# One statistics instruction for two tiles, and roots by a third-order and one Newton step, in the last stage of a two-layer pair kernel

**Profile.** How to read it: one execution, slowest core, us unless ns; L and a number is a source line. 1 busy time by engine, 2 the same in 40 slices (tenths; PEclk the granted TensorE clock), 3 DMA queues, 4 the chain that set the end, 5 groups by cost and what they waited for, 6 DMA issues and landing times. The chain is left out here.

```text
span 1202.0 us, 18810 instructions; the slowest of 8 cores (1188.3 to 1202.0 us)
## 1 busy us (share of the span) xinstructions
PE 979.5 (81%) x5114; PEld 715.0 (59%) x5114; DVE 867.8 (72%) x2138; ACT 773.7 (64%) x1651; POOL 726.4 (60%) x774
## 2 busy tenths in 40 slices
PE   4899999989899898999989975555655649989982
PEld 2788987767677676777767742222222227767761
DVE  6888889999999999999999831111111136999997
ACT  1677778889898898988989951222222214666665
POOL 3677656777787777877778742222222235577774
PEclk8999999999999999999999989889899879999997
DMA  8476667888887888878888769999999977255522
GB/s 278 125 202 183 185 194 220 247 257 244 264 249 240 251 238 277 246 246 251 238 279 253 215 215 327 323 316 328 315 321 318 316 226 259 79 210 209 179 86 105
DMA packets 85142, 285.93 MB, mean 238 GB/s; under 512 B 9264, under 2 KB 34352, under 8 KB 75952
## 3 DMA queue, kind: packets, MB, share of 16 engines
q1 hardware_dynamic: 85040, 284.73, 77.0%
HBM read 180.88 MB, written 103.81 MB: 237 GB/s over the span
## 5 line engine op out<-in xcount | busy, mean ns | idle before, releaser
L616 POOL TENSOR_TENSOR gated_b<-linear,gate 128x512 f32<-128x512 f32 x192 | 247.8, 1291 | 124.0 <-ACT linear L559 120.3
L847 PE MATMUL ps_x<-incoming,a_turned 128*48 128x384 f32 x768 | 158.2, 554 | 107.6 <-DMA incoming<-b_scratch 107.5
L599 POOL TENSOR_TENSOR zn<-incoming,rstd 128x384 f32<-128x384 f32 x252 | 205.1, 829 | 40.9 <-DVE rstd L439 40.9
L415 DVE BATCH_NORM_STATS2 stats<-incoming 128x6 f32<-128x256 f32 x576 | 224.4, 424 | 2.3 <-DMA incoming<-z_all 2.3
L446 DVE TENSOR_TENSOR zt_low<-ps_zt,zt_high 128x512 fp32r<-128x512 f32 x288 | 196.8, 684 | 34.1 <-ACT zt_high L547 33.8
L553 ACT ACTIVATE gate<-ps_gate,bgb_col 128x512 f32<-128x512 f32 x267 | 185.8, 696 | 37.4 <-PE ps_gate L670 30.9
L798 DVE TENSOR_TENSOR raw_weights<-ps_x,raw_weights 112x384 f32<-112x384 f32 x64 | 35.7, 558 | 225.8 <-ACT x_square L813 225.8
L823 POOL TENSOR_TENSOR square_sum<-square_sum,x_square 112x384 f32<-112x384 f32 x64 | 63.8, 997 | 200.0 <-ACT x_square L813 199.6
L547 ACT ACTIVATE zt_high<-ps_zt 128x512 fp32r<-128x512 f32 x288 | 173.6, 603 | 15.9 <-PE ps_zt L662 14.4
L847 PEld LDWEIGHTS ps_x<-incoming,a_turned 128*48 128x48 f32 x768 | 58.9, 135 | 206.6 <-issue 198.1
L662 PE MATMUL ps_zt<-identity,zn 128*128 128x128 f32 x1152 | 173.2, 273 | 7.9 <-POOL zn L610 7.9
(11 more groups left out here) (155 smaller groups left out, 1964.6 us busy)
## 6 DMA issues: line engine op xcount, KB each, us to landing
incoming<-z_all SPq DMA_DIRECT2D x144, 512.0 KB, 8.9
b_scratch<-gated_b SPq DMA_DIRECT2D x71, 1024.0 KB, 6.4
incoming<-b_scratch SPq DMA_DIRECT2D x122, 576.0 KB, 13.3
gate_scratch<-own_gates SPq DMA_DIRECT2D x36, 256.0 KB, 3.1
x_scratch<-x_out SPq DMA_DIRECT2D x128, 72.0 KB, 10.4
fxt<-x_scratch SPq DMA_DIRECT2D x12, 768.0 KB, 7.3
fgate<-gate_scratch SPq DMA_DIRECT2D x12, 768.0 KB, 8.8
fz<-z_rows SPq DMA_DIRECT2D x12, 768.0 KB, 9.7
```

Source lines behind the costliest of these rows:

```text
L415: dve.bn_stats(stats[s % STATS_RING][:, ((g % STATS_G) * GT + t) // 2, :], z_tiles(g)[:, t:t + 2].rearrange("p t c -> p c t")).then_inc(me ...
L599: pool.tensor_tensor(zn[g % zn_ring][:, NORM_ACT:GT], z_tiles(g)[:, NORM_ACT:GT], scale, ALU.mult)\
L616: pool.tensor_tensor(to, linear[of_pool(g) % linear_slots][:], gate[g % gate_slots][:], ALU.mult)\
L847: last = pe.matmul(ps_x[m % x_ring][e * HALF_P:e * HALF_P + R, 0:L], at[:, n, d], b_raw[d % B_RING][:, n * L:(n + 1) * L], start=n == 0, s ...
```

**Starting point.**

| What | Before |
| --- | --- |
| Median of three executions | 1199.14 us (1197.65 to 1199.33) |
| The profiled execution: its time, and the span on its slowest core | 1203.9 us, span 1202.0 us |
| Spans of the eight cores | 1188.3 to 1202.0 us |
| VectorE / TensorE busy, 1050 to 1150 us | 93.82 / 90.87 us of 100 |
| Granted TensorE clock, 1050 to 1150 us | 1.00 |
| VectorE `mixed` (L1171) starts, one round of six rows | 1104.85, 1107.93, 1111.45, 1115.20, 1120.17, 1124.86, then 1128.84 us |
| GpSimd row operations L1279, L1289, L1297, 1057.51 to 1153.46 us | 1000, 996 and 996 ns each |
| Last batch of factors: first small instruction, and the start of the last | 1184.51 and 1190.11 us |

**Computes.**

```python
# layer 0
z_n = layernorm(z)
a = linear(z_n, Wa) * sigmoid(linear(z_n, Wga));  b = linear(z_n, Wb) * sigmoid(linear(z_n, Wgb))
x = layernorm(einsum('bijd,bjkd->bikd', a, b))
y = z + linear(x, Wo) * sigmoid(linear(z_n, Wgo))
# layer 1, pair = y
left  = y @ W_left + b_left + y @ W_eq + b_eq
right_sum = sum(y @ W_right + b_right, axis=2)          # over a row of 384 tokens
out = (left * right_sum * sigmoid(y @ W_gate + b_gate)) @ W_out + b_out
return layernorm(out + y)                               # over 128 channels, eps 1e-5
```

**Patch.** The statistics instruction takes two tiles interleaved by channel (256 elements), so that its two halves are the two tiles' own means and sums of squares; `moments` falls away. Of two rows the even one issues one such instruction and the odd one two, where each row issued three of 128 elements. The inverse root takes seven instructions after the bit trick where it took nine: four of a third-order step and three of a Newton step. A batch has 10 small instructions in place of 17, and they begin behind the sixth row's measurement.

```diff
--- before.py
+++ after.py
@@ -78,7 +78,7 @@
 RSQRT_BITS = float(0x5F3759DF)
 NEWTON_STEPS = 3
 FACTOR_STEPS = 2 + 3 * NEWTON_STEPS
-MOMENT_STEPS = 5
+ROOT_STEPS = 7
 
 
 def wait(engine, semaphore, value):
@@ -87,18 +87,21 @@
         engine.wait_ge(semaphore, value)
 
 
-def moments(dve, stats, work, steps, base):
-
-    double_mean, total, square = work
-
-    dve.tensor_tensor(double_mean, stats[..., 1], stats[..., 4], ALU.subtract).then_inc(steps, 1)
-    dve.tensor_tensor(total, stats[..., 2], stats[..., 5], ALU.add).then_inc(steps, 1)
-    dve.wait_ge(steps, base + 1)
-    dve.scalar_tensor_tensor(square, double_mean, D / 4.0, double_mean, ALU.mult, ALU.mult)\
-        .then_inc(steps, 1)
-    dve.wait_ge(steps, base + 3)
-    dve.tensor_tensor(total, total, square, ALU.add).then_inc(steps, 1)
-    dve.tensor_tensor(double_mean, stats[..., 1], stats[..., 4], ALU.add).then_inc(steps, 1)
+def third_order(dve, term, root, variance, n):
+
+    if n == 0:
+        return dve.tensor_tensor(term, root, root, ALU.mult)
+    if n == 1:
+        return dve.tensor_tensor(term, term, variance, ALU.mult)
+    if n == 2:
+        return dve.scalar_tensor_tensor(term, term, -10.0 / 3.0, term, ALU.add, ALU.mult)
+    if n == 3:
+        return dve.scalar_tensor_tensor(root, term, 5.0, root, ALU.add, ALU.mult)
+    if n == 4:
+        return dve.tensor_tensor(term, root, root, ALU.mult)
+    if n == 5:
+        return dve.scalar_tensor_tensor(term, term, -27.0 / 1024.0, variance, ALU.mult, ALU.mult)
+    return dve.scalar_tensor_tensor(root, term, 9.0 / 16.0, root, ALU.add, ALU.mult)
 
 
 def bass_pair_layers(nc, z_all, z_rows, weights, columns, rows, out):
@@ -857,8 +860,7 @@
 
 def finish(nc, z_view, gate0_view, x_dram, x_sum, square_sum, out_view, const):
 
-    refine_steps = 2 + 3 * NEWTON_STEPS + 1
-    factor_ops = MOMENT_STEPS + refine_steps
+    factor_ops = 2 + ROOT_STEPS + 1
     y_ring = TO_SUM + 2
     x_factors_made = 6 + 3 * NEWTON_STEPS
 
@@ -880,8 +882,8 @@
         xt = sbs("fxt", [D, CR * L], CRING)
         s_sum = sbs("s_sum", [P, CT, D], CRING)
         result = sbs("result", [P, CT, D], CRING)
-        stats = sbs("fstats", [P, FT, 6], FRING)
-        work = [[sb(f"fwork{k}_{n}", [P, FT]) for n in range(3)] for k in range(FRING)]
+        stats = sbs("fstats", [P, FT // 2, 6], FRING)
+        variance, term = sb("fvariance", [P, FT]), sb("fterm", [P, FT])
         rstd = sbs("frstd", [P, FT], FRING)
         shift = sbs("fshift", [P, FT], FRING)
         proj = sbs("proj", [P, L], 2)
@@ -1125,32 +1127,23 @@
 
         @block.vector
         def _(dve):
-            def sum_moments(f):
-                dve.wait_ge(s_measured, (f + 1) * FR)
-
-                wait(dve, normal_ready, (f + 1 - FRING) * FR)
-                k = f % FRING
-                moments(dve, stats[k][:], [x[:] for x in work[k]], factor_steps, f * factor_ops)
-
             def refine(f, n):
                 k = f % FRING
-                double_mean, variance, term = work[k]
                 root = rstd[k]
-                dve.wait_ge(factor_steps, f * factor_ops + MOMENT_STEPS + n)
+                wait(dve, factor_steps, f * factor_ops + n)
                 if n == 0:
-                    done = dve.tensor_scalar(variance[:], variance[:], 1.0 / D, EPS, ALU.mult, ALU.add)
+                    dve.wait_ge(s_measured, (f + 1) * FR)
+                    done = dve.tensor_scalar(variance[:].rearrange("p (m t) -> p m t", t=2), stats[k][:, :, 2:6:3],
+                                             1.0 / D, EPS, ALU.mult, ALU.add)
                 elif n == 1:
+                    wait(dve, normal_ready, (f + 1 - FRING) * FR)
                     done = dve.tensor_scalar(root[:].bitcast(I32), variance[:].bitcast(I32), -0.5, RSQRT_BITS,
                                              ALU.mult, ALU.add)
-                elif n == refine_steps - 1:
-                    done = dve.scalar_tensor_tensor(shift[k][:], double_mean[:], -0.5, root[:],
-                                                    ALU.mult, ALU.mult)
-                elif (n - 2) % 3 == 0:
-                    done = dve.tensor_tensor(term[:], root[:], root[:], ALU.mult)
-                elif (n - 2) % 3 == 1:
-                    done = dve.scalar_tensor_tensor(term[:], term[:], -0.5, variance[:], ALU.mult, ALU.mult)
+                elif n == factor_ops - 1:
+                    done = dve.scalar_tensor_tensor(shift[k][:].rearrange("p (m t) -> p m t", t=2), stats[k][:, :, 1:6:3],
+                                                    -1.0, root[:].rearrange("p (m t) -> p m t", t=2), ALU.mult, ALU.mult)
                 else:
-                    done = dve.scalar_tensor_tensor(root[:], term[:], 1.5, root[:], ALU.add, ALU.mult)
+                    done = third_order(dve, term[:], root[:], variance[:], n - 2)
                 done.then_inc(factor_steps, 1)
 
             def projection(n):
@@ -1183,9 +1176,10 @@
             def measure_s(n):
                 k = slot(n)
                 dve.wait_ge(summed, n + 1)
-                for t in range(LB):
-                    last = dve.bn_stats(stats[(n // FR) % FRING][:, (n % FR) * LB + t],
-                                        s_sum[k][:, (n % CR) * LB + t])
+                for m in range((n % FR) * LB // 2, (n % FR + 1) * LB // 2):
+                    at = (n // 2 * 2 % CR) * LB + 2 * m - (n // 2 * 2 % FR) * LB
+                    last = dve.bn_stats(stats[(n // FR) % FRING][:, m],
+                                        s_sum[k][:, at:at + 2].rearrange("p t c -> p c t"))
                 last.then_inc(s_measured, 1)
 
             def scale_result(n):
@@ -1226,10 +1220,8 @@
                     if exists(row):
                         part(row)
                     if exists(f * FR):
-                        if since + p == 3:
-                            sum_moments(f)
-                        if 0 <= since + p - 4 < refine_steps:
-                            refine(f, since + p - 4)
+                        if 0 <= since + p - 3 < factor_ops:
+                            refine(f, since + p - 3)
 
             def x_factors():
                 def step(done):
```

**Forecast.** The prediction took the last stage to alternate between TensorE and VectorE, three of six rows each. Seven rounds' 9 to 10.5 us and some 1.5 us at the end made about 11.5 us, hence 1187.5 us, range 1182.5 to 1193.

**Effect.** The edit saved 0.64% of the run time.

The changed kernel took 1191.66 us (median of five executions, 1189.27 to 1193.08) against 1199.14 us; the ratio is 0.9936 with a 95% interval of 0.9918 to 0.9953. In this comparison one execution of the kernel before (1235.46 us) and in a later one another (1237.34 us) had a slow die, and both are left out of ratios and means.

A forecast was written before the change was run, and what follows sets the result against it.

The forecast's parts named there:

- dear place: Last stage: a place behind scale_result, add_residual or mix; the shift behind scale_result costs 0.55 us there.
- Only the three slow rows count: Last stage: of six rows, only what leaves the three where small instructions keep VectorE without a pause counts.
- TensorE's floor of 21.8 us a round: Last stage: TensorE's own work, 90.87 us of 100, would allow a 21.8 us round, so doesn't cap the gain.
- The price of a small instruction goes by its place: Last stage: the shift costs 0.55 us behind scale_result; behind the two other parts a small instruction costs 0.1 us.
- GpSimd's row operations hold them up: Last stage: GpSimd's row operations of 1.0 us seem to hold up the shift, which costs 0.55 us.
- The wide measurement costs 0.1 us in odd rows and saves 0.25 us in even ones: 256-element measurements, 424 against 277 ns: about +0.1, -0.25, +0.1 us among the three slow rows.
- The strongest way to the other side: GpSimd holds up five wide measurements in slow rows, 0.7 us each: 2 us loss a round, near 1211 us; slower: 0.03.
- The round's sum: Round of six rows, 23.99 us: 0.5 + 0.55 + 0.15 + 0.05 given as 1.25 to 1.5 us saved.
- The end: Last batch, 5.6 us of small instructions with nothing else to hide them: loses seven, some 1.5 us.
- The sum: Whole kernel: seven rounds give 9 to 10.5 us, the last batch some 1.5 us, together about 11.5 us.

The follow-up runs named there:

- the pairing alone: Changed kernel with the root put back to three Newton steps, two-tile measurement kept: 1195.59 us against 1202.88 us for the kernel before, ratio 0.994.
- a second: Changed kernel as it is, timed once more against the kernel before: 1192.79 us against 1202.62 us, ratio 0.9914.

**Why the prediction was right, and which term was too large.**

**The main cause.** VectorE paces three rows of six in the last stage, and the change takes 1.30 us out of those three: a round went from 23.99 to 22.70 us, of which 4.97, 4.69 and 3.98 us became 4.57, 4.45 and 3.32. The other three rows, paced by TensorE, took 10.35 us before and 10.36 after. Over the stage that is 9.27 us (159.13 to 149.86), and 0.85 us more behind the last mix. Within a round the halves of the change overlap. With the two-tile measurement and the old root, which has two instructions more, the round took 22.86 us, so 1.13 us came without the new root; with the new root alone in the old kernel it took 23.34, and with the moments gone beside it, but narrow measurements, 22.79. So the going of the moments is worth 0.55 us beside the new root and about 1.0 us beside the old one (an estimate: 1.13 less the 0.1 us that the wide measurement brings). It shortens the first slow row, and it lets the factor instructions begin one place earlier. The last dear place, behind scale_result in the third slow row, then stays empty; two instructions fewer empty it as well, and it can be emptied only once.

**Only the three slow rows count: right.** With the root alone, with the pairing alone and with both, the three fast rows stayed at 10.35 or 10.36 us in sum and every gain fell in the slow ones. In the changed kernel one fast row has a 0.74 us wait of VectorE for GpSimd, but TensorE shows no wait from 1120.01 to 1138.66, and with GpSimd's third operation short and that wait gone the three rows still took 10.34. The prediction allowed TensorE's floor of 21.8 us a round; the kernel with the short GpSimd operation got to 21.99 us, with TensorE busy 99.53 of 100 us.

**The price of a small instruction goes by its place: right.** It had 0.55 us behind scale_result and 0.1 us behind the measurement or the projection. With two more instructions put in cheap places (the old root beside the new measurement) the round grew by 0.16 us; with the new root alone in the old kernel it shrank by 0.65 us, all in the row where a dear place went empty. A count of instructions would have given 0.37 us for both.

**GpSimd's row operations hold them up: right, and shown.** The prediction said "as it seems". With GpSimd's third operation cut to 32 of 384 elements, 0.25 us for 1.00, the instruction behind mix took 0.16 us for 0.51 and the round 21.99 us for 22.70, with nothing changed in the small instructions. The Trainium skill, "SBUF — State Buffer", section "Who interferes with whom", states that a VectorE instruction with two SBUF inputs contends with a GpSimd instruction that reads SBUF, and one with at most one SBUF input outside the two-port modes does not. The trace agrees for these: the factor instructions with two SBUF operands end 0.04 us behind GpSimd's, while the measurement (one SBUF input, 0.42 us at 1120.31) and `s_sum` (one input in PSUM, 0.54 us at 1119.32) pass at their full pace while GpSimd works. The bit trick of the kernel before has one SBUF input and was held all the same, 0.66 us with its end 0.04 us behind GpSimd's; whether it ran in a two-port mode no trace here shows. The runs show that GpSimd's operation holds the small instructions, and not by what means.

**The wide measurement costs 0.1 us in odd rows and saves 0.25 us in even ones: right.** Two wide ones take 0.68 us of VectorE, one 0.34, three narrow ones 0.59. With narrow ones the slow rows took 4.49, 4.69 and 3.26 us for 4.57, 4.45 and 3.32, and the round was 0.1 us longer. The strongest way to the other side, that GpSimd would hold the wide measurement up by 0.7 us, did not come: a single one took 0.42 us with GpSimd busy or idle.

**The round's sum: right, its upper end without a source.** By slow row the terms come to 0.4, 0.25 and 0.6 us, and 0.40, 0.24 and 0.66 were measured. Their sum is 1.25 us; the prediction wrote 1.25 to 1.5 and carried 10 us for seven rounds, and no term stands for the upper quarter. 1.30 us were measured.

**The end: this term was too large.** The prediction took 1.5 us for the last batch, as if all that seven instructions less save there reached the end. The batch, from its first small instruction to whatever follows its last, went from 5.80 us (1184.51 to 1190.31) to 4.17 (1173.22 to 1177.39). But a scale_result of 0.46 us that used to stand inside it came behind it, and the batch began 5.78 us behind the last mix and not 5.42, as the two wide measurements ahead of it took longer and the last matmuls ended later. 0.85 us were left on the slowest core. They were less elsewhere: on the eight cores the end took 21.9 to 23.0 us for 22.9 to 23.2, a mean of 0.5 us less. On the two cores that saved 1.0 us the granted clock was 1.00 while the last six matmuls of `ps_o` ran, in 0.94 us. On four others it was 0.50 by then, the six took 1.65 us, and nearly the whole saving of the end was gone; on the last two, the slowest core among them, they took 1.14. In the kernel before only one core of eight showed it (1.09 us). TensorE's last two waits ahead of them, 0.66 and 0.95 us, were the same on every core of both kernels, so why the clock fell on some is open. The prediction had no term for this.

**The sum.** 11.5 us were forecast, of which 10 in the rounds (9.27 measured) and 1.5 at the end (0.85). That is 10.1 us on the slowest core; the medians fell by 7.5 us in the first comparison and by 9.8 us in a second, and the mean of the cores' spans by 10.0 us in the second. The stage is 9.2 us shorter on every core (159.0 to 159.2 us before, 149.8 to 149.9 after). The metric is the slowest of eight cores, and the cores reach the first mix of the stage at moments spread from 981 to 995 us before and 983 to 993 us after. The shortfall of the first comparison, 2.6 us, is well inside that spread; that the spread made it is likely and not shown. So of some 4 us by which the forecast of 1187.5 us was too low, 0.7 are the rounds, 0.65 the end, and the rest is open.

**What to carry to other kernels.**

When an engine paces only some of the rows, price a change by the places in its program that it empties in those rows, not by the number of instructions: here two instructions more, in cheap places, cost 0.16 us a round, and two fewer saved 0.65 us where they emptied a dear one. What two parts of a change are worth depends on which of them is already in. Two savings that empty the same place don't add (1.13 and 0.65 us alone, 1.30 us together). If a tiny VectorE instruction takes several times its usual duration, look for a GpSimd operation that ends at the same moment; making that one shorter may be worth as much as making fewer of the others.

**What the runs showed of the hardware.**

- The hold-up stands in no idle time. An 18-element instruction with two SBUF inputs showed as 0.51 to 0.78 us busy with no idle before it, where it takes 0.16 us with GpSimd idle, and its end lay 0.04 or 0.05 us behind the end of GpSimd's operation. One with a single SBUF input, the bit trick, showed 0.66 us with the same end.
- Cutting a GpSimd operation from 1.00 to 0.25 us gave back 0.35 us of VectorE in each of the two slow rows where a small instruction stood behind it, and moved the round by 0.71 us.
- The wide measurement, interleaved over two tiles at a stride of 128 elements, took 418 ns in this stage and the 256-element one of the first stage 424 ns. From start to start one held VectorE for 0.34 us and two in a row for 0.68 us.
- At the end of the changed kernel the granted TensorE clock fell from 1.00 to 0.50 ahead of the last six matmuls on four cores of eight and not on two, with the same waits of TensorE ahead (0.66 and 0.95 us); the six took 1.65 us for 0.94.
